# A three-stage token kernel: other max-plus shares, first operands loaded early, aggregate moved back, Wd product over seven units

## The chip, the cores and the metric

The kernel runs on one core of a Trainium2 chip. A core has TensorE (PE, matrix products into PSUM), VectorE (DVE), ScalarE (ACT), GpSimd (POOL) and SyncE (SP, which here only issues DMAs), and 16 DMA engines. The metric is the device time of one execution in microseconds (us). Before the change it is 14235.34 us, the median of three runs from 14231.41 to 14237.79.

## The reference, cut to what matters

x has 64 x 256 = 16384 tokens of 256 numbers. A GNN layer comes first, an FFN second, each with a layernorm ahead and a sum with its input behind:

```
x = x + gnn(layernorm(x), adj)
    agg = eps * x + adj @ x                     # 64 blocks of 256 x 256
    h   = silu(rmsnorm(agg @ W1 + b1))          # 1024 hidden
    out = h @ W2 + b2
x = x + ffn(layernorm(x))
    t    = max over d of (x[:, d] + Wt[f, d]) + bt[f]         # max-plus, 256 d, 1024 f
    cvx  = max over 8 of (t * sl + of);  ccv = min over 8 of (t * sl + of)
    trop = s * cvx + (1 - s) * ccv
    out  = (g * trop + (1 - g) * gelu(x @ Wc + bc)) @ Wd + bd,   g = sigmoid(x @ Wg + bg)
```

## The kernel before, in words

Four stages stand one behind the other, with a barrier between them. `stage_prepare` lays out weights. `stage_gnn` runs 32 iterations of 512 tokens (4 tiles of 128). `stage_tropical` computes t, for all tokens and all 1024 f. `stage_ffn` does the rest in 16 tiles of 1024 tokens.

**GNN.** TensorE's work of an iteration stands in a written order (`step`, L538 on): the hidden products of iteration i (8 feature tiles, L507), the transposes of the next adjacency, the transposes of the norm of iteration i - 3, and then, interleaved, the projection of iteration i - 1 (four token tiles, L529, of eight products each), the sum of squares (L519) and the aggregate of iteration i + 1 (L481). The order is project 0, squares, project 1, aggregate, project 2 and 3. The aggregate writes the PSUM region that the transposed norm also uses, so it waits until VectorE has read that (`rest_done`, L738). ScalarE copies the aggregate (L582) ahead of its eight Silus (L638), and the next hidden products wait for the copy. SP loads x and adjacency two iterations ahead, stores x1, and stores the normed tokens three iterations late (`store_norm`): transposed (xT), differences of neighbours (dx), and the differences in three bf16 parts (dxs). Iteration i works on block i of the tokens.

**Max-plus.** The maximum over d is built as a running chain. The tokens are split in three shares, each worked by its own engine over all f. ScalarE has 6 blocks of 972 tokens: TensorE adds a difference to a running value in PSUM, ScalarE applies a Relu in place (L1117), 12288 passes in all. VectorE has 9 blocks of 990 tokens: TensorE adds the difference of two steps, VectorE takes the maximum with a row from HBM, broadcast to 128 partitions (L1141), 9216 passes in all. GpSimd has the remaining 1642 tokens: for each of 256 d and two halves of f it does two adds of 2 x 1642 elements (L1016) and four limits of 1642 (L1021), and at the end of each half it stores its four results (L1045). TensorE (`span`, L1061) feeds ScalarE and VectorE in one fixed order, four passes of the one to three of the other. Its moving operands `ax` and `vx` are blocks of dxs in SBUF; `load_first` brings their first block in at the start of the stage, from SP's and ScalarE's queues, with the operands' weights (`awt`, `vwt`). VectorE's blocks run from the end of the tokens to the front. SP keeps eight row buffers full (L922). GpSimd clears four output buffers (L999) before its first add, because the first unit already stores them.

**FFN.** A tile's work is cut into 8 units, one for each 128 f. In a unit ScalarE and VectorE work the 8 + 8 lines of cvx and ccv on t; part of it goes over TensorE, a chain of three `link`s (L1370) with a Relu of ScalarE (L1511) after each. Between the links TensorE does two products x @ Wc and x @ Wg into two PSUM slots (L1351), one to two units ahead of the unit whose lines are worked (`AHEAD` = 3 and `ahead` = f + 1 + k); ScalarE reads them with Gelu (L1454) and Tanh (L1450). After them TensorE does a share of the Wd product of the tile before (`down`, L1386): 64 products a tile, 11 a unit in units 1 to 6; the profile counts two records to a product. VectorE adds each pair of output tiles to x1 (`finish`, L1636) after units 2, 3, 5 and 6 (`TAKE`). Then SP stores the output, reloads x1 for the next tile and GpSimd adds the bias to it with an accumulating DMA (L1326). The last tile's Wd product runs after all units (`last_down`, L1429), and VectorE's last four additions (L1658) wait for it and for the bias.

Of the kernel before, what the change touches and what calls it, by code (L numbers as in the profile page):

```python
# [18 lines left out]
P = 128  # L19
# [15 lines left out]
A_WIDE, V_WIDE = 972, 990  # L35
# [27 lines left out]
def early(i):  # L63

    return isinstance(i, int) and i < 2


class Shared:
# [35 lines left out]
    def hold_weights(self, ctx):  # L104

        self.wt = ctx.enter_context(self.nc.sbuf_tensor("wt", [P, self.FT, self.D + 1], F32))
        self.cut = ctx.enter_context(self.nc.sbuf_tensor("cut", [P, self.FT, self.D // 2], F32))

        self.ax, self.vx = (ctx.enter_context(self.nc.sbuf_tensor(n, [P, self.D // UNIT, BANK], BF16))
                            for n in ("ax", "vx"))  # L110
        self.awt = ctx.enter_context(self.nc.sbuf_tensor("awt", [P, 2, UNIT, 2, P], BF16))
        self.vwt = ctx.enter_context(self.nc.sbuf_tensor("vwt", [P, 2, UNIT // 2, 2, P], BF16))

# [140 lines left out]
def stage_gnn(s):  # L254
# [11 lines left out]
    with ExitStack() as ctx:  # L266
# [84 lines left out]
        with nc.Block() as block:  # L351
            @block.sync
            def _(sp):
                def store(i, par):
                    sp.wait_ge(x1_done, i + 1)
                    sp.dma_start(ov[:, ds(i * TT, TT), :], x1[:, par]).then_inc(x1_out[par], 16)

                def load_x(i, par):
                    sp.dma_start(xin[:, par], xv[:, ds(i * TT, TT), :]).then_inc(ld_x[par], 16)

                def load_adj(i, par):
                    sp.dma_start(adj[:, par], av[:, ds(i * TT, TT), :]).then_inc(ld_a[par], 16)

                def step(i, hh, par):
# [11 lines left out]
                    if late(i):  # L376
                        store_norm(i - 3)

                def store_norm(j):
                    sp.wait_ge(xT_done, j + 1)  # L380
                    sp.dma_start(s.xT_d.rearrange("(c p) t -> p c t", p=P)[:, :, j * W:(j + 1) * W], nxT[:]).then_inc(n_out, 16)
                    sp.wait_ge(dxT_done, j + 1)
                    sp.dma_start(s.dx_d.rearrange("(c p) t -> p c t", p=P)[:, :, j * W:(j + 1) * W],
                                 ndx[:].rearrange("p (c w) -> p c w", w=W)).then_inc(n_out, 16)
                    sp.wait_ge(lo_done, j + 1)
                    for m in range(PARTS):
                        sp.dma_start(s.dxs_d[m].rearrange("(c p) t -> p c t", p=P)[:, :, j * W:(j + 1) * W],
# [67 lines left out]
            def _(pe):  # L455
# [82 lines left out]
                def step(i, hh, par):  # L538
# [9 lines left out]
                    if not is0(i):  # L548
                        project(i - 1, 1 - par, (1,))
# [4 lines left out]
                    if not is0(i):  # L554
                        project(i - 1, 1 - par, range(2, TT))
# [95 lines left out]
            def _(dve):  # L651
# [134 lines left out]
                assert FT > FINISH and FT == TT + 4  # L786
# [23 lines left out]
def stage_tropical(s):  # L810
# [28 lines left out]
    X_IN = 2 * 16  # L839
    PASSES = 2 * D  # L840
    A_SPAN, V_SPAN = 2 * 2 * D, 3 * 2 * NQ
    with ExitStack() as ctx:
# [15 lines left out]

        ax_in = [sem("t_ax_in0"), sem("t_ax_in1"), sem("t_ax_in2")]
        vx_in = [sem("t_vx_in0"), sem("t_vx_in1"), sem("t_vx_in2")]  # L860
        awt_in, vwt_in = [sem("t_awt_in0"), sem("t_awt_in1")], [sem("t_vwt_in0"), sem("t_vwt_in1")]
# [9 lines left out]

        def part_of(u):
            return 0 if u < 8 else 1 if u < NU - 1 else 2

        GROUP = (8, 7, 1)

        def halves(width):
            return (0, 0, BANK), (HALF, BANK, width)

        def load_first(eng, x, units, begin, width, arrived):  # L880

            u0, u1 = units
            k = part_of(u0)
            eng.sem_inc(arrived[k], (GROUP[k] - PARTS) * X_IN)
            for p0, lo, hi in halves(width):
                for m in range(PARTS):
                    of = s.dxs_d[m, u0 * UNIT:u1 * UNIT, begin + lo:begin + hi]
                    eng.dma_start(x[p0 + m * UNIT:p0 + (m + 1) * UNIT, u0:u1, 0:hi - lo],
                                 of.rearrange("(u j) t -> j u t", j=UNIT)).then_inc(arrived[k], 16)

        with nc.Block() as block:
            @block.sync
            def _(sp):
# [11 lines left out]

                def load_awt(n):

                    at = (n // NU % (FT // 2)) * D + n % NU * UNIT
                    for p0 in (0, HALF):
                        sp.dma_start(awt[p0 + SEL:p0 + ROWS, n % 2], s.ws_d[:, at:at + UNIT]).then_inc(awt_in[n % 2], 16)  # L910

                def load_vwt(n):
                    at = (n // NU % (FT // 2)) * NQ + n % NU * UQ
                    for p0 in (0, HALF):
                        sp.dma_start(vwt[p0 + SEL:p0 + ROWS, n % 2], s.wp_d[:, at:at + UQ]).then_inc(vwt_in[n % 2], 16)
# [22 lines left out]
                def unit(c, i, k):  # L938
# [8 lines left out]
                    load_vwt(Q * NU + u + 1)  # L947
                    if kk == 0:
                        load_awt(n + 1)
                    elif kk == 2:  # L950
                        load_awt(n + 2)
# [37 lines left out]
            def _(pool):  # L989
# [8 lines left out]
                for x in (*aout, *vout):  # L998
                    pool.memset(x[:], 0.0).then_inc(room_clear, 1)  # L999
# [125 lines left out]
            def _(dve):  # L1125
                dve.sem_inc(v_maxed, 2 * XR)
# [25 lines left out]
def stage_ffn(s):  # L1152
# [38 lines left out]
    DOWN_SLOTS = FT - 2  # L1191
# [3 lines left out]
    with ExitStack() as ctx:  # L1195
# [43 lines left out]
        AHEAD = 3  # L1239
# [20 lines left out]
        with nc.Block() as block:  # L1260
# [81 lines left out]
            def _(pe):  # L1342
                NB = W // BANK

                def product(n, w, f, par, slot, banks=range(NB), fresh=False):

                    if not fresh and banks[0] == 0:
# [8 lines left out]
                def product_ahead(i, f, par, k, banks=range(NB)):  # L1356

                    ahead = f + 1 + k
# [32 lines left out]
                def step(i, h, par):  # L1391
                    for f in range(FT):
                        if f == FT - 2 and not is_last(i):
                            pe.wait_ge(ld_xT[1 - par], (h + par) * 16 + 16)
                        if is0(i) and f == 0:

                            link(i, f, 0)
                            pe.wait_ge(ld_wc, 16)
                            product(1, wc, 0, 0, 1, fresh=True)
                            link(i, f, 1)  # L1400
                            product(2, wg, 1, 0, 0)
                            link(i, f, 2)
                            product_ahead(i, f, par, 0)
                        else:
                            link(i, f, 0)
                            product_ahead(i, f, par, 0, range(NB // 2))
                            link(i, f, 1)
                            product_ahead(i, f, par, 0, range(NB // 2, NB))
                            link(i, f, 2)
# [38 lines left out]
            def _(act):  # L1448
# [7 lines left out]
                def product_ahead(i, f, h, par, k):  # L1456

                    ahead = f + 1 + k
# [3 lines left out]
                    if k == 0:  # L1462
                        if ahead == FT and not is0(i):
                            act.wait_ge(o_ready, i * OQ)
                        gelu_of(ahead % FT, par if ahead < FT else 1 - par, 1)
                    else:

                        if f >= 2:
                            act.wait_ge(added[par][f % 2], h * ADDS + f // 2 * 16)
                        elif not is0(i):  # L1470
                            act.wait_ge(added[1 - par][f % 2], (h + par) * ADDS)
# [12 lines left out]
                def step(i, h, par):  # L1484
                    for f in range(FT):
# [31 lines left out]
                        if first:  # L1517
                            read_first(0)
                        link(1)
                        if first:  # L1520
                            read_first(1)
# [3 lines left out]
                        if first:  # L1525
                            read_first(2)
# [11 lines left out]

                def read_first(n):
# [154 lines left out]
```

## Time and profile before

| What | Value |
|---|---|
| Median of the runs | 14235.34 us |
| Profiled execution, time and span | 14235.59 us, 14233.8 us |
| Busy share of the span: PE, DVE, ACT, POOL | 73%, 97%, 94%, 76% |
| DMA: moved, mean rate | 3360.55 MB, 236 GB/s |
| FFN's first load goes out at | 12038.53 us |
| Max-plus's first load of GpSimd goes out at | 1255.83 us |

The profile shows one execution. Times in it are us from the span's start. A busy share is a mean over stages with different limits: VectorE's and ScalarE's high shares come from the max-plus stage. Rows of the timeline merge neighbouring instructions of one line, with their count; in brackets stands how long the engine was idle before and which instruction or DMA released it. The chain of waits follows the last instruction back to what released it.

### The profile page before, as it was taken

The numbers are of one execution on the slowest core, as the hardware profiler recorded it, in microseconds if no ns is written. First come the engines' busy times: TensorE is split into PE (matmuls) and PEld (weight loads), VectorE is DVE, ScalarE is ACT, GpSimd is POOL, SyncE is SP. The second block draws the span as 40 slices with busy tenths as digits, with TensorE's granted clock in tenths as the row PEclk, the third lists the DMA queues.
The fourth block names the chain that finished last, engine by engine and source line by source line (L and its number), as shares of the span: only waits on it lengthen the run. The fifth ranks groups of instructions, "written<-read, shape, count | busy, mean of one in ns | idle before, by whom it ended". The sixth has DMA issues, their size and how long they took to land. (4 is left out here: it accounts for less than half of the span.)

```text
span 14233.8 us, 230479 instructions
## 1 busy us (share of the span) xinstructions
PE 10419.8 (73%) x53084; PEld 3872.7 (27%) x53084; DVE 13773.6 (97%) x12827; ACT 13372.4 (94%) x15021; POOL 10835.8 (76%) x3921
## 2 busy tenths in 40 slices
PE   8996666666666666666666666666666666999999
PEld 5663111111111111111111111111111112444545
DVE  7887999999999999999999999999999998999999
ACT  5556999999999999999999999999999999999998
POOL 2336999999999999999999999999999910111111
PEclk9998999999999999999999999999999999999999
DMA  3225888888888888888888888888888876555555
GB/s 91 95 94 183 275 275 278 281 277 276 277 278 282 278 275 279 277 284 279 276 277 277 281 280 274 278 279 280 279 277 277 278 246 211 124 123 126 123 127 117
DMA packets 1098611, 3360.55 MB, mean 236 GB/s; under 512 B 123572, under 2 KB 349628, under 8 KB 1095490
## 3 DMA queue, kind: packets, MB, share of 16 engines
q1 hardware_dynamic: 971400, 2760.94, 59.4%
q0 software_dynamic: 124000, 587.15, 13.7%
q8 instruction: 458, 7.50, 0.2%
q10 hardware_dynamic: 2400, 2.07, 0.1%
q14 instruction: 353, 2.89, 0.1%
HBM read 3036.00 MB, written 163.79 MB: 225 GB/s over the span
## 5 line engine op out<-in xcount | busy, mean ns | idle before, releaser
L1117 ACT ACTIVATE t_achain<-t_achain 128x972 f32<-128x972 f32 x12240 | 10696.1, 1250 | 48.2 <-PE t_achain L1061 48.2
L1141 DVE SCALAR_TENSOR_TENSOR t_vchain<-t_row,cut,t_vchain 128x990 f32<-128x990 f32 x9144 | 10644.8, 1248 | 53.7 <-DMA t_row<-dx_scratch 49.7
L1061 PE MATMUL t_achain<-ax,awt 64*128 64x512 bf16 (+1 forms) x24576 | 4760.2, 376 | 3443.6 <-ACT t_achain L1117 3130.3
L1016 POOL TENSOR_TENSOR t_grun<-t_grun,t_grow 128x3284 f32<-128x3284 f32 x1020 | 6687.5, 6556 | 7.0
L1061 PE MATMUL t_vchain<-vx,vwt 64*128 64x512 bf16 (+1 forms) x18432 | 3617.8, 374 | 87.9 <-DVE t_vchain L1141 43.6
L1021 POOL TENSOR_SCALAR t_grun<-t_grun,wt 128x1642 f32<-128x1642 f32 x2040 | 3291.9, 1620 | 0.2
L1061 PEld LDWEIGHTS t_achain<-ax,awt 64*128 64x128 bf16 x24576 | 1177.6, 92 | 7737.5 <-ACT t_achain L1117 7678.8
L1322 POOL DMA_DIRECT2D f_cl<-f_gate x127 | 109.3, 861 | 1542.6 <-DVE f_gate L1570 1516.9
L1061 PEld LDWEIGHTS t_vchain<-vx,vwt 64*128 64x128 bf16 x18432 | 906.0, 93 | 1029.9 <-DVE t_vchain L1141 979.9
L1506 ACT ACTIVATE f_piece<-f_t,coef 128x1024 f32<-128x1024 f32 x768 | 920.9, 1232 | 6.6 <-DVE f_ccv L1602 6.6
L1370 PE MATMUL f_chain<-f_t,f_diag 128*128 128x512 f32 x1536 | 752.4, 613 | 154.5 <-ACT f_chain L1511 77.4
L430 POOL TENSOR_TENSOR g_sqa<-g_sq 128x512 f32<-128x512 f32 x32 | 40.6, 1268 | 656.6 <-ACT g_sq L618 656.6
L1351 PE MATMUL f_ps_h<-f_xT,f_wc 128*128 128x512 f32 x1024 | 485.1, 597 | 0.0
L1500 ACT ACTIVATE f_piece<-f_t,f_dif 128x1024 f32<-128x1024 f32 x384 | 460.7, 1233 | 19.6 <-DVE f_cvx L1622 18.7
L1351 PE MATMUL f_ps_h<-f_xT,f_wg 128*128 128x512 f32 x1024 | 460.4, 592 | 2.3 <-DMA f_wg<-in_L_ffn_Wg 2.3
L1315 POOL TENSOR_SCALAR f_diag<-ident,f_dif 128x128 f32<-128x128 f32 x16 | 10.1, 640 | 591.7 <-DVE f_rel L1557 591.7
L529 PE MATMUL g_ps_y<-g_w,g_h 128*128 128x256 f32 x2048 | 458.3, 380 | 0.0
L507 PE MATMUL g_ps_h<-g_agg,g_w 128*128 128x512 f32 x1024 | 451.6, 594 | 4.2 <-DVE g_h L753 2.7
L1370 PEld LDWEIGHTS f_chain<-f_t,f_diag 128*128 128x128 f32 x1536 | 290.2, 193 | 518.9 <-issue 261.8
L1386 PE MATMUL f_ps_o<-f_wd,f_cl 128*128 128x256 f32 x1920 | 429.1, 379 | 0.0
L529 PEld LDWEIGHTS g_ps_y<-g_w,g_h 128*128 128x128 f32 x2048 | 387.5, 190 | 64.8 <-issue 14.8
L618 ACT ACTIVATE g_sq<-g_h 128x512 f32<-128x512 f32 x256 | 161.1, 630 | 253.0 <-DVE g_h L753 248.2
(133 smaller groups left out, 6802.6 us busy)
## 6 DMA issues: line engine op xcount, KB each, us to landing
t_row<-dx_scratch SPq DMA_DIRECT2D x4608, 495.0 KB, 6.0
t_grow<-dx_scratch POOLq DMA_DIRECT2D x256, 1642.0 KB, 10.9
f_t<-t_scratch SPq DMA_DIRECT2D x128, 512.0 KB, 4.1
f_cvx<-f_ccv POOLq DMA_DIRECT2D x127, 512.0 KB, 6.4
f_cl<-f_gate POOLq DMA_DIRECT2D x127, 512.0 KB, 4.4
t_scratch<-t_vout SPq DMA_DIRECT2D x74, 495.0 KB, 4.9
vx<-dxs_scratch SPq DMA_DIRECT2D x576, 48.0 KB
vx<-dxs_scratch SPq DMA_DIRECT2D x576, 44.8 KB
```

The costliest lines, as they stand in the source:

```text
L507: mm = pe.matmul(ps_h[:, f % 2], w1[:, c, f * P:(f + 1) * P], agg[:, c], start=(c == 0), stop=(c == DH - 1))
L529: mm = pe.matmul(ps_y[:, t], h[:, par, f, t * P:(t + 1) * P], w2[:, f], start=(f == 0), stop=(f == FT - 1))
L1016: pool.tensor_tensor(grun[:, f:f + 2], old, src, ALU.add).then_inc(g_moved, 1)
L1021: pool.tensor_scalar(grun[:, f], grun[:, f], BIG, s.wt[:, half * GF + f, d + 1:d + 2], ALU.min, ALU.max).then_inc(g_maxed, 1)
L1061: mm = pe.matmul(chain[:, lo:hi], weights[p0:p0 + HALF], x[p0:p0 + HALF, 0:hi - lo], start=first, stop=True, skip_group_check=True)
L1117: act.activation(achain[g][:, 0:AW], achain[g][:, 0:AW], ACT.Relu).then_inc(a_relued, 1)
L1141: ins = dve.scalar_tensor_tensor(chain, row[:, r], cut, chain, ALU.max, ALU.max)
L1351: mm = pe.matmul(ps_h[:, slot, b * BANK:(b + 1) * BANK], w[:, c, f * P:(f + 1) * P], xT[:, par, c, b * BANK:(b + 1) * BANK], start=(c == 0 ...
L1370: mm = pe.matmul(chain[:, b * BANK:(b + 1) * BANK], diag[:, f, m], t[:, f % TR, b * BANK:(b + 1) * BANK], start=False, stop=True, skip_gro ...
L1386: mm = pe.matmul(ps_o[:, q % 2, k % OT], cl[:, par, f, k * P:(k + 1) * P], wd[:, f], start=(f == 0), stop=(f == FT - 1))
L1500: act.activation(piece[:, k % AR], ti, ACT.Relu, bias=dif[:, 2 * side + 1, f, p:p + 1], scale=dif[:, 2 * side, f, p:p + 1]).then_inc(piece ...
L1506: act.activation(piece[:, k % AR], ti, ACT.Identity, bias=s.coef[:, 2 * side + 1, f, p:p + 1], scale=s.coef[:, 2 * side, f, p:p + 1]).then ...
```

## The change

`A_WIDE` and `V_WIDE` go from 972 and 990 to 964 and 986, so GpSimd's share goes from 1642 to 1726 tokens. In the GNN iteration i now works on block (i - 2) modulo 32, and SP loads the first operands of the max-plus stage in iterations 12 to 15. The clears go from GpSimd to VectorE, and SP waits for them later. The aggregate goes behind project 2. In the FFN the products run one unit less ahead, and the Wd product is spread over units 1 to 7, ten products in each of the first six and four in the seventh; `TAKE` becomes 2, 4, 5 and 7.

```diff
-A_WIDE, V_WIDE = 972, 990
+A_WIDE, V_WIDE = 964, 986
...
+                def block_of(i):
+                    return (i - 2) % NI
...
                 def load_x(i, par):
-                    sp.dma_start(xin[:, par], xv[:, ds(i * TT, TT), :]).then_inc(ld_x[par], 16)
+                    at = block_of(i) * TT
+                    sp.dma_start(xin[:, par], xv[:, at:at + TT, :]).then_inc(ld_x[par], 16)
...
+                def max_plus_loads(n):
+                    sp.wait_ge(n_out, N_OUT * 4)
+                    begin = s.T - V_WIDE
+                    if n == 0:
+                        s.load_vwt(sp, 0)
+                        s.load_awt(sp, 0)
+                        s.load_first(sp, s.vx, (0, 8), begin, V_WIDE, s.vx_in)
+                    elif n == 1:
+                        s.load_first(sp, s.vx, (8, 15), begin, V_WIDE, s.vx_in)
+                    elif n == 2:
+                        s.load_first(sp, s.ax, (0, 8), 0, A_WIDE, s.ax_in)
+                    else:
+                        s.load_first(sp, s.ax, (8, 15), 0, A_WIDE, s.ax_in)
...
                     if late(i):
                         store_norm(i - 3)
+                    if 12 <= i < 16:
+                        max_plus_loads(i - 12)
...
                     squares(i)
                     if not is0(i):
-                        project(i - 1, 1 - par, (1,))
+                        project(i - 1, 1 - par, range(1, TT - 1))
                     if not last:
                         if late(i):
                             pe.wait_ge(rest_done, i - 2)
                         aggregate(i + 1, 1 - par)
                     if not is0(i):
-                        project(i - 1, 1 - par, range(2, TT))
+                        project(i - 1, 1 - par, (TT - 1,))
...
                     rows(b, passes, u * UQ)
-                    load_vwt(Q * NU + u + 1)
+                    if i == 0 and k == 0:
+                        sp.wait_ge(room_clear, 4)
+                    s.load_vwt(sp, Q * NU + u + 1)
...
-                load_vwt(0)
-                load_awt(0)
-                load_first(sp, vx, (0, 8), v_begin(0), VW, vx_in)
-                sp.wait_ge(room_clear, 4)
...
                 load_rows(0)
-                for x in (*aout, *vout):
-                    pool.memset(x[:], 0.0).then_inc(room_clear, 1)
...
-                load_first(act, ax, (0, 8), 0, AW, ax_in)
-                load_first(act, vx, (8, NU - 1), v_begin(0), VW, vx_in)
-                load_first(act, ax, (8, NU - 1), 0, AW, ax_in)
                 act.sem_inc(a_relued, 2)
...
             def _(dve):
+                for x in (*aout, *vout):
+                    dve.memset(x[:], 0.0).then_inc(room_clear, 1)
                 dve.sem_inc(v_maxed, 2 * XR)
...
-    DOWN_SLOTS = FT - 2
+    DOWN_SLOTS = FT - 1
...
-        AHEAD = 3
+        AHEAD = 1
...
-                    ahead = f + 1 + k
+                    ahead = f + k
...
-                        if f == FT - 2 and not is_last(i):
+                        if f == FT - 1 and not is_last(i):
                             pe.wait_ge(ld_xT[1 - par], (h + par) * 16 + 16)
...
                     if k == 0:
-                        if ahead == FT and not is0(i):
-                            act.wait_ge(o_ready, i * OQ)
-                        gelu_of(ahead % FT, par if ahead < FT else 1 - par, 1)
+                        if f == 0 and not early(i):
+                            act.wait_ge(o_ready, (i - 1) * OQ)
+                        gelu_of(f, par, 1)
```

`load_first`, `load_awt` and `load_vwt` move into `Shared` as they are: `load_first` issues six DMAs, of 16 partitions each. The first unit of the FFN had two more products ahead of the others and three reads of its own on ScalarE (`read_first`); it now has one read.

## Rows read from the trace of the kernel before

**Rows 1.** Timeline, max-plus end: start, duration (us), engine, line, instruction, count.

```profile
11445.34 2.21 POOL L1045 DMA_DIRECT2D t_scratch<-t_grun  x4 [0.30 <-POOL t_grun L1016]
...
12030.27 2.40 DVE L1139 SCALAR_TENSOR_TENSOR t_vout<-t_row,cut,t_vchain 128x990 f32<-128x990 f32 x2
...
12038.53 0.35 SPq L1278 DMA_DIRECT2D f_t<-t_scratch  x1
```

**Rows 2.** Timeline, max-plus passes of ScalarE and VectorE without a pause.

```profile
11979.00 51.04 ACT L1117 ACTIVATE t_achain<-t_achain 128x972 f32<-128x972 f32 x58
...
1317.53 12.82 DVE L1141 SCALAR_TENSOR_TENSOR t_vchain<-t_row,cut,t_vchain 128x990 f32<-128x990 f32 x11 [0.27 <-DMA t_row<-dx_scratch]
```

**Rows 3.** Timeline, max-plus start, GpSimd and VectorE; in brackets idle before, releaser.

```profile
1255.83 0.92 POOL L994 DMA_DIRECT2D t_grow<-dx_scratch  x1 [13.46 <-POOLq L351]
...
1278.26 7.08 DVE L1141 SCALAR_TENSOR_TENSOR t_vchain<-t_row,cut,t_vchain 128x990 f32<-128x990 f32 x6 [27.13 <-DMA t_row<-dx_scratch]
...
1310.22 7.03 DVE L1141 SCALAR_TENSOR_TENSOR t_vchain<-t_row,cut,t_vchain 128x990 f32<-128x990 f32 x6 [12.45 <-DMA t_row<-dx_scratch]
```

**Rows 4.** Waits of TensorE, GNN, 200:1170: total us, times, longest us.

```profile
PE g_ps_a L481 <- DVE n_xn L738: 22.1, 27, 0.9
```

**Rows 5.** Chain of waits, last FFN tile: start, us, what ran.

```profile
14151.61 1.72 PE f_chain L1370 x4
14153.33 3.43 PE f_ps_h L1351 x8
14156.76 4.75 PE f_ps_o L1386 x22
```

**Rows 6.** Chain of waits, first FFN tile, one unit apart.

```profile
12128.40 2.37 ACT f_piece L1500 x2
...
12143.82 2.38 ACT f_piece L1500 x2
```

**Rows 7.** Timeline, VectorE, first hidden tile of a GNN iteration.

```profile
1169.27 0.75 DVE L753 TENSOR_SCALAR g_h<-g_ps_h,b 128x512 f32<-128x512 f32 x1 [0.88 <-PE g_ps_h L507]
```

**Rows 8.** Groups of ScalarE, VectorE: count, busy us, mean ns, idle before.

```profile
L1117 ACT ACTIVATE t_achain<-t_achain 128x972 f32<-128x972 f32 x12240 | 10696.1, 1250 | 48.2 <-PE t_achain L1061 48.2
L1141 DVE SCALAR_TENSOR_TENSOR t_vchain<-t_row,cut,t_vchain 128x990 f32<-128x990 f32 x9144 | 10644.8, 1248 | 53.7 <-DMA t_row<-dx_scratch 49.7 <-PE t_vchain L1061 1.0 <-issue 0.6
...
L582 ACT ACTIVATE g_agg<-g_ps_a 128x512 f32<-128x512 f32 x64 | 38.2, 597 | 79.8 <-PE g_ps_a L481 79.8
L601 ACT ACTIVATE n_dx<-g_ps_a 128x1024 f32<-128x1024 f32 x32 | 32.7, 1023 | 5.5 <-PE g_ps_a L498 5.5
```

**Rows 9.** Groups of instructions of GpSimd.

```profile
L1016 POOL TENSOR_TENSOR t_grun<-t_grun,t_grow 128x3284 f32<-128x3284 f32 x1020 | 6687.5, 6556 | 7.0
L1021 POOL TENSOR_SCALAR t_grun<-t_grun,wt 128x1642 f32<-128x1642 f32 x2040 | 3291.9, 1620 | 0.2
...
L433 POOL TENSOR_TENSOR g_sqa<-g_sqa,g_sq 128x512 f32<-128x512 f32 x192 | 243.9, 1270 | 66.6 <-ACT g_sq L618 58.0
...
L1016 POOL TENSOR_TENSOR t_grun<-wt,t_grow 128x3284 f32<-128x3284 f32 x4 | 22.6, 5656 | 24.6 <-DMA t_scratch<-t_grun 14.9 <-DMA t_grow<-dx_scratch 9.7
...
L1315 POOL TENSOR_SCALAR f_diag<-ident,f_dif 128x128 f32<-128x128 f32 x16 | 10.1, 640 | 591.7 <-DVE f_rel L1557 591.7
```

**Rows 10.** DMA issues, whole span: count, KB each, median us to landing.

```profile
t_scratch<-t_grun POOLq DMA_DIRECT2D x8, 821.0 KB, 15.1
```

**Rows 11.** DMA issues from 14190 us to the end.

```profile
out_x<-f_x SPq DMA_DIRECT2D x1, 1024.0 KB, 6.7
f_x<-x_scratch SPq DMA_DIRECT2D x1, 1024.0 KB, 5.3
f_x<-bd POOLq DMA_DIRECT2D x1, 1024.0 KB, 9.8
```

**Rows 12.** Timeline, VectorE, last additions of the FFN.

```profile
14195.34 0.68 DVE L1636 TENSOR_TENSOR f_x<-f_ps_o,f_x 128x512 f32<-128x512 f32 x1
...
14228.00 0.69 DVE L1658 TENSOR_TENSOR f_x<-f_ps_h,f_x 128x512 f32<-128x512 f32 x1 [11.40 <-PE f_ps_h L1429]
```

More of the change, by code:

```diff
@@ L65, in early, with part_of, halves @@
     return isinstance(i, int) and i < 2
+GROUP = (8, 7, 1)
+X_IN = 2 * 16
+def part_of(u):
+    return 0 if u < 8 else 1 if u < 15 else 2
+def halves(width):
+    return (0, 0, BANK), (HALF, BANK, width)
 class Shared:
@@ L112, in hold_weights, with load_first, load_awt, load_vwt @@
         self.vwt = ctx.enter_context(self.nc.sbuf_tensor("vwt", [P, 2, UNIT // 2, 2, P], BF16))
+        self.ax_in, self.vx_in = ([ctx.enter_context(self.nc.semaphore(f"t_{n}_in{k}")) for k in range(3)]
+                                  for n in ("ax", "vx"))
+        self.awt_in, self.vwt_in = ([ctx.enter_context(self.nc.semaphore(f"t_{n}_in{k}")) for k in range(2)]
+                                    for n in ("awt", "vwt"))
+    def load_first(self, eng, x, units, begin, width, arrived):
+        u0, u1 = units
+        k = part_of(u0)
+        eng.sem_inc(arrived[k], (GROUP[k] - PARTS) * X_IN)
+        for p0, lo, hi in halves(width):
+            for m in range(PARTS):
+                of = self.dxs_d[m, u0 * UNIT:u1 * UNIT, begin + lo:begin + hi]
+                eng.dma_start(x[p0 + m * UNIT:p0 + (m + 1) * UNIT, u0:u1, 0:hi - lo],
+                              of.rearrange("(u j) t -> j u t", j=UNIT)).then_inc(arrived[k], 16)
+    def load_awt(self, eng, n):
+        nu = self.D // UNIT
+        at = (n // nu % (self.FT // 2)) * self.D + n % nu * UNIT
+        for p0 in (0, HALF):
+            eng.dma_start(self.awt[p0 + SEL:p0 + ROWS, n % 2], self.ws_d[:, at:at + UNIT]).then_inc(self.awt_in[n % 2], 16)
+    def load_vwt(self, eng, n):
+        nu, uq = self.D // UNIT, UNIT // 2
+        at = (n // nu % (self.FT // 2)) * (self.D // 2) + n % nu * uq
+        for p0 in (0, HALF):
+            eng.dma_start(self.vwt[p0 + SEL:p0 + ROWS, n % 2], self.wp_d[:, at:at + uq]).then_inc(self.vwt_in[n % 2], 16)
 def newton_rsqrt(dve, sh, n, var, root, done, at):
@@ L784, in step @@
                         lowest(i - 3)
-                assert FT > FINISH and FT == TT + 4
+                assert FT > FINISH and FT == TT + 4 and 2 * W >= max(A_WIDE, V_WIDE)
                 steps_late(dve, NI, step)
@@ L870, in v_begin @@
             return b * -VW + (T - VW)
[L872 to L889, printed above, removed]
         with nc.Block() as block:
@@ L1345, in product @@
                 def product(n, w, f, par, slot, banks=range(NB), fresh=False):
-                    if not fresh and banks[0] == 0:
+                    if not fresh and banks[0] == 0 and not (isinstance(n, int) and n < 2):
                         pe.wait_ge(h_read, n - 1)
@@ L1456, in product_ahead @@
                 def product_ahead(i, f, h, par, k):
-                    ahead = f + 1 + k
+                    ahead = f + k
                     if is_last(i) and ahead >= FT:
@@ L1517, in step @@
                         if first:
-                            read_first(0)
+                            act.wait_ge(h_ready, 1)
+                            gate_of(0, 0)
                         link(1)
-                        if first:
-                            read_first(1)
                         relu(2, 1, C1 - 1)
```

61 lines of the change are left out of this document (19 added, 42 removed).

## Prediction

> **What bounds the kernel now.** The kernel has four stages, each ended by a barrier, so each is judged by what ends last in it. I read the groups of instructions first, then the timeline at the two ends of the max-plus stage, the waits in the GNN, and the chain of waits in the FFN.
>
> Max-plus holds three quarters of the span. Its end is what the reader has to see: GpSimd issues the stores of its share at 11445.34, VectorE's last pass ends at 12030.27 + 2.40 = 12032.67, and the FFN's first load goes out at 12038.53 [rows 1]. GpSimd idles for nearly 590 us while the two other engines carry the end. ScalarE and VectorE keep step, four passes to three, because TensorE feeds both in one order. ScalarE paces them: 58 passes take 51.04 us and one lasts 1.25, so (51.04 - 1.25)/57 = 0.8735 us a pass, 3.494 a set of four, while VectorE, catching up after a stall, needs (12.82 - 1.25)/10 = 1.157, 3.471 for its three [rows 2, 8]. The sets number 12288/4 = 3072. The stage also starts badly: GpSimd's first load goes out at 1255.83, VectorE's first pass begins at 1278.26 and it stalls 12.45 us more at 1310, each time for a row from HBM [rows 3].
>
> In the GNN TensorE is all but full; its one repeated wait there is 22.1 us over 27 iterations, in front of the aggregate, for VectorE's remainder [rows 4]. In the FFN the chain runs over TensorE: three links of 1.72, two products of 3.43 and 22 records of Wd product at 4.75 make 16.77 us a unit [rows 5], while a unit without Wd product takes 12143.82 - 12128.40 = 15.42, set by ScalarE and VectorE [rows 6].
>
> **GNN: aggregate after project tiles 1 and 2.** By then the remainder is long read, so up to 22.1/27 = 0.82 us an iteration goes, in 28 iterations 23. What is late next is VectorE: it waits 0.88 us for the first hidden tile after its last work of an iteration [rows 7], so its own loop is only 0.88 shorter, and it covers the whole gain. ScalarE copies the aggregate later in the iteration and then loads its table, behind which the Silu waits; the next hidden needs that copy, and the last project tile still covers it. I take -20, bounds -23 and 0 (VectorE's loop already the limit). The 28 operand and weight loads go to SP's queue in four iterations, behind the norm stores and ahead of the next x1 store; inputs are loaded two iterations ahead and x1 has two buffers, so nobody waits. Uncovered, a late x1 store would hold VectorE's next-but-one finish. The wait added before those loads is for the norms of the first four iterations, stored by iteration 7, and the loads come at 12: it never holds SP. The block order moves no work.
>
> **Max-plus: start.** Gone from the start are 24 transfers of the first operands, which shared the DMA engines with the first rows. Still there are the rows, GpSimd's first load, and, new on VectorE, four clears. `sem_inc(v_maxed)` stands behind the clears, and SP's first row waits for it; I price a clear at no more than a pass of the same width, 4 x 1.157 = 4.6 us. The delay is now 1278.26 - 1255.83 + 12.45 = 34.9 us [rows 3]. Gain between 0 (rows alone are slow) and 34.9 - 4.6 = 30; I take 25, since what queued ahead of the rows is gone.
>
> **Max-plus: widths.** ScalarE: 512 to 1024 elements cost 0.597 and 1.023 [rows 8], 0.83 ns an element, so 8 fewer give 6.7 ns a pass and 12288 x 6.7 ns = 82 us. VectorE drops 4 elements (about 4 ns by its 1.157 us for 990): its three passes need 3.459 against ScalarE's new 3.467, so ScalarE still paces. With the start, VectorE ends 107 earlier.
>
> GpSimd gets 1726 instead of 1642 tokens: 1024 adds of 168 more elements and 2048 limits of 84 more. Adds: 6.556 at 3284 in place and 1.270 at 512 in place give 1.91 ns an element, +0.320; through the origin +0.335; from 512 to the add of a broadcast (5.656) +0.266 [rows 9]. Limits: 1.620 at 1642 in proportion +0.083; against 0.640 at 128 +0.054 [rows 9]; I take 0.070. So +328 + 143 = +471, bounds +383 and +515. From 1255.83 GpSimd took 10189.5 to its stores; with 471, and 17 for issuing and landing four stores (2.21 and 15.1 [rows 1, 10]), it ends 10678 behind the stage's start. VectorE ends at 12032.67 - 1255.83 - 107 = 10670 and needs 5.9 for stores and barrier [rows 1]: 10676. It is a dead heat; the later of two uncertain ends is worse than either, so I take 10680 for a stage of 12038.53 - 1255.83 = 10782.7: -103.
>
> The Trainium skill (GPSIMD Engine Reference, Elementwise side-by-side cycle accounting) speaks against this change: a two-input GpSimd operation costs about 2.6 cycles an element at 1.2 GHz, the two operands taking turns at one read port. By an estimate from that page the 168 elements would cost 0.364 us, GpSimd would end some 45 us later than I have it and last, and the kernel would take about 14,125. The trace shows 6.556/3284 = 2.0 ns an element [rows 9], less than the page's 2.17, so I keep the rows.
>
> **FFN.** Products run one unit less ahead. Their places among links and ScalarE's reads stay, so within a unit nothing shifts. The first unit loses two products in sequence, -6.9 [rows 5], which return in the last units beside other work. Wd product: 20 records in six units and 8 in the seventh. Five intervals a tile that TensorE sets shrink by 2 x 0.216 = 0.43; the sixth unit's two extra records and the seventh's eight (12.0 + 1.7 = 13.8 us) lie under the 15.42 of the other engines: 15 x 5 x 0.43 = -32. Worst bound 0, if VectorE's unit with an output addition were as long as TensorE's.
>
> The last addition of a tile moves a unit later, and at the very end nothing covers it: at 14195.34 it released store, reload of x1 and bias accumulate; one unit later it ends near 14212.3, then 6.7 + 5.3 + 9.8 lead to 14234, where VectorE's final additions began at 14228.00 [rows 11, 12]. That is +6, where the bound without it is about +2, the eight records. Two waits are new in place: ScalarE's Gelu of a tile's first unit waits for all Wd products of the tile before the last, ended a unit earlier on TensorE; SP's store of an output tile waits for the later addition, and behind it in SP's queue stand the next t tile, released at the same moment, and the x1 reload, which nobody needs for a unit. Sum -33; I take -30, as the later stores meet other transfers.
>
> **Sum.** 14235.6 (the profiled execution, 0.3 above the median) - 20 - 103 - 30 = 14,083. Its own range is 14,060 to 14,105.
>
> **Rivals.**
> 1. GpSimd ends last. Place: the add's row. For it: both costs in proportion, +515; against it: the smaller slope to 512. Its end is then 10722, the stage gains 61: 14235.6 - 20 - 61 - 30 = 14,125.
> 2. The FFN gives nothing: VectorE's 15.42 and its additions take over the units. For it: the margin under 16.34 is small; against it: the chain names TensorE. 14,113.
> 3. The change of loads doesn't do what it says: rows are the limit at the start even without the operands. For it: both stalls end on a row; against: those rows queued behind operands. Only 5 gained, 14,103, if GpSimd is not later.
> 4. Slower: the wider add falls into a costlier form. For it: two adds of one shape differ by 0.9 us (5.656 and 6.556) [rows 9]; against: 512 and 3284 lie on one slope. With another 0.9 on 1020 adds GpSimd ends 918 later: 14,083 + 914 = about 15,000. It decides for slower from about 0.15 us on an add beyond my 0.32.
>
> **How the numbers follow.** Forecast 0.46, rivals 0.27, 0.12, 0.06 and 0.04, and 0.05 for all gains in full (GNN 23, stage 112, FFN 39: 14,062). Range 14,055 to 14,145: it holds the forecast and rivals 1 to 3 with some of their spread. No change that this kernel's measurement can tell is within 0.2%, 28 us: 0.03, a heap of half gains. Faster 0.93, slower 0.04.
>
> **What would show it.** ScalarE's pass at 0.867 us; GpSimd's add at 6.88 and limit at 1.69; GpSimd's stores within 30 us of VectorE's last pass; VectorE's first pass some 10 us behind the first load and no second stall above 3; TensorE's wait for the remainder gone and an iteration 0.7 shorter; FFN units at 16.34; the final additions waiting for the bias. The prediction is wrong if the add grows by more than 0.35, if the sets stay above 3.48 us, or if FFN units stay at 16.7.

## The result, and the profile after

The changed kernel takes 14045.68 us (median) beside 14236.57 for the kernel before on the same chip: a ratio of 0.9865, with a 95% interval from 0.9849 to 0.9881. One of its four executions, 14328.75 us at a granted clock of 0.895 where the others have 0.99, is left out of that. The gain is 191 us. The prediction, 14,083, had a gain of 153, and the lower end of its range, 14,055, lay 9 us above the time.

The profiled execution took 14045.45 with a span of 14043.7. By the same cuts as before (GpSimd's first load, the FFN's first load, the end of the span) the gain of 190.1 splits like this:

| stage | before | after | change | predicted |
|---|---|---|---|---|
| up to max-plus | 1255.83 | 1227.01 | -28.8 | -20 |
| max-plus | 10782.70 | 10686.75 | -96.0 | -103 |
| FFN | 2195.27 | 2129.94 | -65.3 | -30 |

Max-plus first. The groups of the changed kernel that answer to [rows 8, 9] (line, engine, operation, tiles, count, busy us, mean ns, idle before):

```profile
L1143 ACT ACTIVATE t_achain<-t_achain 128x964 f32<-128x964 f32 x12240 | 10614.5, 1235 | 33.1 <-PE t_achain L1090 33.1
L1169 DVE SCALAR_TENSOR_TENSOR t_vchain<-t_row,cut,t_vchain 128x986 f32<-128x986 f32 x9144 | 10566.1, 1243 | 28.7 <-DMA t_row<-dx_scratch 25.4
L1045 POOL TENSOR_TENSOR t_grun<-t_grun,t_grow 128x3452 f32<-128x3452 f32 x1020 | 7026.6, 6889 | 7.0
L1050 POOL TENSOR_SCALAR t_grun<-t_grun,wt 128x1726 f32<-128x1726 f32 x2040 | 3434.7, 1690 | 0.2
```

ScalarE is 81.6 us less busy and waits 15.1 less: 96.7, the whole gain of the stage. GpSimd's add grew by 0.333 us and its limit by 0.070. The stage's end in the timeline (start, duration, engine, line) answers to [rows 1]:

```profile
11897.26 2.21 POOL L1074 DMA_DIRECT2D t_scratch<-t_grun  x4 [0.30 <-POOL t_grun L1045]
...
11905.05 2.39 DVE L1167 SCALAR_TENSOR_TENSOR t_vout<-t_row,cut,t_vchain 128x986 f32<-128x986 f32 x2
...
11913.76 0.35 SPq L1306 DMA_DIRECT2D f_t<-t_scratch  x1
```

GpSimd, 590 us early before, now stores 10 us ahead of VectorE's end. The start, which answers to [rows 3]:

```profile
1227.01 0.92 POOL L1025 DMA_DIRECT2D t_grow<-dx_scratch  x1 [13.45 <-POOLq L393]
...
1231.40 2.40 DVE L1169 SCALAR_TENSOR_TENSOR t_vchain<-t_row,cut,t_vchain 128x986 f32<-128x986 f32 x2 [0.74 <-DMA t_row<-dx_scratch]
1236.41 16.27 DVE L1169 SCALAR_TENSOR_TENSOR t_vchain<-t_row,cut,t_vchain 128x986 f32<-128x986 f32 x14 [2.62 <-DMA t_row<-dx_scratch]
1258.40 7.01 DVE L1169 SCALAR_TENSOR_TENSOR t_vchain<-t_row,cut,t_vchain 128x986 f32<-128x986 f32 x6 [5.71 <-DMA t_row<-dx_scratch]
```

In the GNN TensorE's timeline shows the aggregate (L548) between two project groups, with no idle time in brackets, where [rows 4] had 27 waits:

```profile
846.46 7.07 PE L596 MATMUL g_ps_y<-g_w,g_h 128*128 128x256 f32 x32
853.37 3.62 PE L548 MATMUL g_ps_a<-g_adjT,g_xn 128*128 128x256 f32 x16
856.82 3.62 PE L596 MATMUL g_ps_y<-g_w,g_h 128*128 128x256 f32 x16
```

In the FFN a unit that TensorE sets takes 16.33 us, where the records of [rows 5] made 16.77. But the largest single change is elsewhere. ScalarE begins each unit with one instruction (L1481 before, L1501 after), and the distance between two of these is a unit's length. The FFN is a loop over pairs of tiles, and at its five turns, from the second tile of a pair to the first of the next, that unit (from a tile's first beginning to its second) was far longer than its neighbours:

| turn | 1 | 2 | 3 | 4 | 5 |
|---|---|---|---|---|---|
| before, us | 21.90 | 21.70 | 21.72 | 21.75 | 21.66 |
| after, us | 17.49 | 16.92 | 17.42 | 17.31 | 16.92 |

VectorE's timeline at the first turn, before:

```profile
12590.94 1.23 DVE L1626 TENSOR_TENSOR f_ccv<-f_ccv,f_piece 128x1024 f32<-128x1024 f32 x1
12594.98 1.28 DVE L1600 SCALAR_TENSOR_TENSOR f_cvx<-f_t,coef,f_piece 128x1024 f32<-128x1024 f32 x1 [2.81 <-ACT f_piece L1500]
12600.90 1.28 DVE L1602 SCALAR_TENSOR_TENSOR f_ccv<-f_t,coef,f_piece 128x1024 f32<-128x1024 f32 x1 [4.64 <-ACT f_piece L1506]
```

and after:

```profile
12452.68 0.68 DVE L1646 TENSOR_TENSOR f_x<-f_ps_o,f_x 128x512 f32<-128x512 f32 x1
12455.60 1.28 DVE L1610 SCALAR_TENSOR_TENSOR f_cvx<-f_t,coef,f_piece 128x1024 f32<-128x1024 f32 x1 [2.24 <-issue]
12456.80 1.28 DVE L1612 SCALAR_TENSOR_TENSOR f_ccv<-f_t,coef,f_piece 128x1024 f32<-128x1024 f32 x1
```

Two stops became one. ScalarE's pieces, which the brackets before name, were there earlier (the two that L1600 and L1602 read had ended by 12592.09), so they are not the reason. The DMA view has a queue for code. Before, of the stretches 12593:12594 and 12599:12600 (packets, MB, share of 16 engines):

```profile
q14 instruction: 1, 0.01, 2.0%
...
q14 instruction: 1, 0.01, 1.9%
```

After, of 12453:12454:

```profile
q14 instruction: 2, 0.02, 4.0%
```

and of 12460:12461:

```profile
q14 instruction: 1, 0.01, 1.9%
```

Ahead of each resumption there is a load of code, though the view does not say for which engine. Before, two loads lay 6.1 us apart, one in each stop. After, the first stop has two packets, and another comes 6.4 us behind them. Written out on VectorE alone (e4_unroll, below), the kernel keeps one packet in that place (12452:12453) and has none in the 11 us behind it, at all five turns. So one of the two belongs to another engine, and VectorE seems to have two loads before and after; what is gone after is its stop for the second.

### The profile page after: what moved, and what is told of

Read it like the earlier page. It is cut to its first block and busy times, and to the rows that moved or that the text cites. A ratio compares the mean times of both kernels' runs of the same rounds, so it can differ in the third digit from the quotient of the medians.

```text
span 14043.7 us, 230479 instructions
## 1 busy us (share of the span) xinstructions
PE 10428.5 (74%) x53084; PEld 3894.0 (28%) x53084; DVE 13696.6 (98%) x12831; ACT 13287.5 (95%) x15021; POOL 11315.4 (81%) x3917
## 5 line engine op out<-in xcount | busy, mean ns | idle before, releaser
L1143 ACT ACTIVATE t_achain<-t_achain 128x964 f32<-128x964 f32 x12240 | 10614.5, 1235 | 33.1 <-PE t_achain L1090 33.1
L1169 DVE SCALAR_TENSOR_TENSOR t_vchain<-t_row,cut,t_vchain 128x986 f32<-128x986 f32 x9144 | 10566.1, 1243 | 28.7 <-DMA t_row<-dx_scratch 25.4
L1045 POOL TENSOR_TENSOR t_grun<-t_grun,t_grow 128x3452 f32<-128x3452 f32 x1020 | 7026.6, 6889 | 7.0
L1090 PE MATMUL t_vchain<-vx,vwt 64*128 64x474 bf16 (+1 forms) x18432 | 3638.2, 373 | 148.5 <-DVE t_vchain L1169 59.3
L1050 POOL TENSOR_SCALAR t_grun<-t_grun,wt 128x1726 f32<-128x1726 f32 x2040 | 3434.7, 1690 | 0.2
L1364 POOL DMA_DIRECT2D f_cvx<-f_ccv x127 | 108.8, 857 | 363.0 <-DVE f_ccv L1636 363.0
L1414 PEld LDWEIGHTS f_ps_o<-f_wd,f_cl 128*128 128x128 f32 x1920 | 364.8, 190 | 94.4 <-issue 50.2
```

The source lines that it names most:

```text
L1045: pool.tensor_tensor(grun[:, f:f + 2], old, src, ALU.add).then_inc(g_moved, 1)
L1050: pool.tensor_scalar(grun[:, f], grun[:, f], BIG, s.wt[:, half * GF + f, d + 1:d + 2], ALU.min, ALU.max).then_inc(g_maxed, 1)
L1090: mm = pe.matmul(chain[:, lo:hi], weights[p0:p0 + HALF], x[p0:p0 + HALF, 0:hi - lo], start=first, stop=True, skip_group_check=True)
L1143: act.activation(achain[g][:, 0:AW], achain[g][:, 0:AW], ACT.Relu).then_inc(a_relued, 1)
L1169: ins = dve.scalar_tensor_tensor(chain, row[:, r], cut, chain, ALU.max, ALU.max)
L1414: mm = pe.matmul(ps_o[:, q % 2, k % OT], cl[:, par, f, k * P:(k + 1) * P], wd[:, f], start=(f == 0), stop=(f == FT - 1))
```

## The experiments

Two theories for the turns. CODE: VectorE's second stop depends on where the loop's first instruction lies in its program; the change put four clears on VectorE in an earlier stage, and all later code moved by four. SCHEDULE: the FFN's new order removed it. The first four runs decide that, and split the gain into parts.

**e1_ffn**, the FFN part alone, with the lines that follow from its two sizes:

```
-    DOWN_SLOTS = FT - 2
+    DOWN_SLOTS = FT - 1
-        AHEAD = 3
+        AHEAD = 1
```

> The kernel before with the FFN part alone (products one unit less ahead, Wd product over seven units). The FFN stage went from 2195.3 us to 2129.9 in the changed kernel, 65.4 shorter; 22.7 of that lie at the five turns of its loop over tiles (each about 21.75 before, 17.21 after), where VectorE stops twice before (2.8 and 4.6 us) and once after (2.2). Theory CODE: VectorE's second stop at a turn comes from where its loop's first instruction lies in its program, and went because four clears were put on VectorE in an earlier stage. Without those clears both stops stay, the turns stay near 21.5, and the stage is 42 to 43 shorter: about 14,193. Rival SCHEDULE: the new order of products and additions at the turn removed it; the turns are 17.2 and the stage is 65 shorter: about 14,171.

Measured: 14191.41 beside 14237.33, ratio 0.9969 (0.9958 to 0.9981); FFN 2153.2 us, 42.0 shorter; turns 21.94 to 21.97. VectorE at a turn:

```profile
12576.88 0.68 DVE L1618 TENSOR_TENSOR f_x<-f_ps_o,f_x 128x512 f32<-128x512 f32 x1
12579.77 1.28 DVE L1582 SCALAR_TENSOR_TENSOR f_cvx<-f_t,coef,f_piece 128x1024 f32<-128x1024 f32 x1 [2.21 <-issue]
12585.95 1.28 DVE L1584 SCALAR_TENSOR_TENSOR f_ccv<-f_t,coef,f_piece 128x1024 f32<-128x1024 f32 x1 [4.90 <-issue]
```

Both stops are there with the new schedule, so SCHEDULE falls.

**e2_layout**, the kernel before with four instructions more:

```
+                for n in range(4):
+                    dve.memset(pad[:, n:n + 1], 0.0)
                 dve.sem_inc(alu_done, ENDS)
                 steps(dve, NI, step)
```

> The kernel before with four one-element clears (of a new, unused tile) in VectorE's program ahead of its FFN loop, and nothing else. They cost well under 1 us. CODE: the turns of the FFN's loop fall from about 21.75 to about 17.2 us and the kernel takes some 22 us less: 14,214. SCHEDULE: nothing changes, 14,236.

Measured: 14219.75 beside 14237.33, ratio 0.9988 (0.9978 to 0.9998); FFN 2173.7, 21.5 shorter (max-plus, untouched, was 8.4 longer in the profiled execution); turns 17.09 to 17.14. VectorE at a turn:

```profile
12596.92 1.23 DVE L1627 TENSOR_TENSOR f_ccv<-f_ccv,f_piece 128x1024 f32<-128x1024 f32 x1
12600.95 1.28 DVE L1601 SCALAR_TENSOR_TENSOR f_cvx<-f_t,coef,f_piece 128x1024 f32<-128x1024 f32 x1 [2.80 <-ACT f_piece L1501]
12602.15 1.28 DVE L1603 SCALAR_TENSOR_TENSOR f_ccv<-f_t,coef,f_piece 128x1024 f32<-128x1024 f32 x1
```

Four idle instructions (on `pad`, a new tile that nothing else uses) remove the second stop and leave the first: CODE. That a block of code ended between the loop's first pass (L1600) and its second (L1602), and ends ahead of both now, so that the next load comes while VectorE still has instructions to run, fits the rows; no view shows the blocks themselves, so this reason is not shown. The Trainium skill (Runtime: NRT & Kernel Launch, Instruction fetch mechanics) says that an engine's instruction memory is a small queue that is refilled in order, and that a taken branch to code outside it waits for a load. The trace agrees for the first stop, 2.8 us at the branch with its packet; the second, 4.6 us, lies in straight code behind it.

**e3_gnn**, the aggregate alone:

```
-                        project(i - 1, 1 - par, (1,))
+                        project(i - 1, 1 - par, range(1, TT - 1))
 ...
-                        project(i - 1, 1 - par, range(2, TT))
+                        project(i - 1, 1 - par, (TT - 1,))
```

> The kernel before with the GNN's aggregate moved behind project tiles 1 and 2, and nothing else. Theory RESTART: a wait of TensorE costs more than the idle time in front of the aggregate says (0.82 us an iteration), since the next group of matrix products also loses its overlap with the group before (0.16) and runs 0.07 longer; an iteration goes from 35.78 to 34.72, the kernel gains 28 to 29: 14,208. Rival OTHER: the aggregate alone gives the 0.82 us of the wait, 22, and the remaining 6 came from the changed order of blocks and loads: 14,214.

Measured: 14209.92 beside 14237.33, ratio 0.9981 (0.9971 to 0.999); max-plus begins at 1226.17, 29.7 earlier. The aggregate alone gives the stage's whole 28.8: RESTART. (The time alone, whose interval holds 14,208 and 14,214, does not decide.) What one wait cost is read from group to group. The aggregate in the kernel before:

```profile
835.16 3.69 PE L481 MATMUL g_ps_a<-g_adjT,g_xn 128*128 128x256 f32 x16 [0.88 <-DVE n_xn L738]
```

It begins 0.88 us behind the modelled end of its predecessor and takes 3.69. In the changed kernel, without a wait, it begins 0.16 ahead of that end (846.46 + 7.07 = 853.53 against 853.37) and takes 3.62. So a wait costs 0.23 more than the idle column says: 0.82 + 0.23 = 1.05 on the mean, and iterations went from 35.78 to 34.72.

**e4_unroll**, VectorE's FFN without a loop:

```
-                steps(dve, NI, step)
+                for i in range(NI):
+                    step(i, i // 2, i % 2)
```

> The changed kernel with VectorE's FFN program written out for all 16 tiles in place of a loop over pairs of tiles; the other engines keep their loops, and all work is the same. CODE: no turn, so VectorE's remaining stop (2.2 us at each of five turns) and what follows it in the next two units goes; each pair of tiles loses about 2 to 4 us, in all 11 to 18: 14,028 to 14,035. SCHEDULE (the stops come from the other engines' arrival at the turn): no change, 14,046.

Measured: 14035.09, ratio 0.9858 (0.9841 to 0.9874), 10.6 less than the changed kernel. Their intervals overlap, so the stage is the better witness: FFN 2122.1, 7.8 shorter than 2129.9. In the four other runs with the changed kernel's FFN (e8 to e11) it took from 2128.3 to 2135.2. VectorE has no stop at the first turn:

```profile
12451.59 0.68 DVE L1646 TENSOR_TENSOR f_x<-f_ps_o,f_x 128x512 f32<-128x512 f32 x1
12452.19 1.28 DVE L1610 SCALAR_TENSOR_TENSOR f_cvx<-f_t,coef,f_piece 128x1024 f32<-128x1024 f32 x1
12453.39 1.28 DVE L1612 SCALAR_TENSOR_TENSOR f_ccv<-f_t,coef,f_piece 128x1024 f32<-128x1024 f32 x1
```

What is left of the turn (17.55, 16.10, 17.27, 15.96 and 17.24 us) shows on TensorE, where four chain products take 3.54 us and others 1.88:

```profile
12448.10 1.88 PE L1398 MATMUL f_chain<-f_t,f_diag 128*128 128x512 f32 x4
...
12453.69 3.54 PE L1398 MATMUL f_chain<-f_t,f_diag 128*128 128x512 f32 x4 [1.99 <-ACT f_chain L1531]
```

**e5_load**, the early loads, the block order and the clears on VectorE alone:

```
-                load_vwt(0)
-                load_awt(0)
-                load_first(sp, vx, (0, 8), v_begin(0), VW, vx_in)
 ...
+                    if 12 <= i < 16:
+                        max_plus_loads(i - 12)
```

> The kernel before with the loads part alone: first max-plus operands loaded within the GNN, last blocks first, and the four clears on VectorE in place of GpSimd; widths, GNN order and FFN as before. The start's stalls should fall as in the changed kernel, where ScalarE's waits over the whole stage went from 48.2 to 33.1 us: 15 to 21 gained. CODE: the four clears also stand ahead of VectorE's FFN loop in its program, so the loop's turns fall from 21.75 to 17.2 us, 22 more: 14,194 to 14,200. Without that effect: 14,216 to 14,222.

Measured: 14197.31 beside 14242.56, ratio 0.9967 (0.9954 to 0.9979). Max-plus is 19.1 shorter and the FFN, which this edit does not touch, 17.9; its turns are 17.11 to 17.17. So 17.9 of the 45 us that the early loads seem to give come from the FFN, whose turns fell as in e2_layout: from the clears' place in VectorE's program.

**e6_width**, the shares alone (`A_WIDE, V_WIDE = 964, 986`).

> The kernel before with the shares 1726, 964 and 986 and nothing else. ScalarE's pass falls from 0.8735 to 0.8667 us (82 over 12288 passes). Theory PAIR: ScalarE and VectorE still end the stage, GpSimd's stores go out some 10 us ahead of VectorE's last pass; 80 to 83 gained: 14,154 to 14,157. Rival GPSIMD: its share, 481 longer, ends last and gives 10 or more of it back: 14,165 or above. The FFN's turns stay at 21.75.

Measured: 14160.78 beside 14242.56, ratio 0.9942 (0.9925 to 0.9959): 81.8. Max-plus is 10700.90, 81.8 shorter. GpSimd stores at 11927.96 and VectorE ends at 11948.57 + 2.39: PAIR. (That is 23 us ahead, where I expected 10.) The four parts sum to 45.9 + 27.4 + 45.3 + 81.8 = 200 against 191 for all together. By the stages that each touches, in the profiled executions, the sum is 42.0 + 29.7 + 19.1 + 17.9 + 81.8 = 190.5 against 190.1.

**e7_unroll_all**, as e4_unroll, for TensorE and ScalarE too.

> The changed kernel with the FFN programs of VectorE, TensorE and ScalarE written out for all 16 tiles (e4_unroll had VectorE's alone, 10.6 us less than the changed kernel). Theory CODE: TensorE's four chain products that took 3.54 us instead of 1.88 and ScalarE's 0.68 at a turn go too, and the units at the turns become 15.3: the five units still hold 7.6 us above that, so 14,027 to 14,031. Rival: these are meetings of transfers at a tile's start, and remain: 14,035.

Measured: 14036.6, ratio 0.9853 (0.9837 to 0.987): no faster than e4_unroll, where 14,027 to 14,031 was expected. The turns did become 15.30 to 15.32 and the FFN 2118.6, 3.5 shorter, but max-plus was 4.6 longer, for a reason that its end shows:

```profile
11900.38 2.38 DVE L1167 SCALAR_TENSOR_TENSOR t_vout<-t_row,cut,t_vchain 128x986 f32<-128x986 f32 x2
...
11905.23 2.22 POOL L1074 DMA_DIRECT2D t_scratch<-t_grun  x4 [0.30 <-POOL t_grun L1045]
...
11918.03 0.35 SPq L1306 DMA_DIRECT2D f_t<-t_scratch  x1
```

Here GpSimd ended 9 us later behind the stage's start than in the changed kernel and came last: its limits took 1693 ns in place of 1690, 5.2 us in all, its adds 1.4 more, its waits for loads and stores 2.8 more; the FFN began 12.8 us behind its stores. By that distance the changed kernel's GpSimd, 11897.26 + 12.8 = 11910.1, was hidden by 3.7 us. The dead heat is real, and either engine can come last.

**e8_v988** was to free GpSimd from that dead heat by 18 tokens (`A_WIDE, V_WIDE = 964, 988`).

> The changed kernel with VectorE's share at 988 instead of 986 tokens a block, and so GpSimd's at 1708: its stores go out some 100 us earlier (18 tokens of 5.72 us), VectorE's three passes need about 3.465 us against ScalarE's four in 3.467. Theory PAIR: ScalarE and VectorE end the stage in the changed kernel, GpSimd's stores being just hidden: the time stays within 5 us of 14,046. Rival GPSIMD: its last stores held the barrier there, and without them the FFN's first load goes out earlier by up to 10: about 14,036 to 14,040. If VectorE becomes the pace, some 5 to 15 are lost instead: 14,050 to 14,060.

Measured: 14531.82, ratio 1.0202 (1.0185 to 1.0219), 486 slower than the changed kernel, which no theory had. GpSimd's add, with 36 elements fewer, took 0.51 us more:

```profile
L1045 POOL TENSOR_TENSOR t_grun<-t_grun,t_grow 128x3416 f32<-128x3416 f32 x1020 | 7544.1, 7396 | 7.1
L1050 POOL TENSOR_SCALAR t_grun<-t_grun,wt 128x1708 f32<-128x1708 f32 x2040 | 3408.6, 1678 | 0.2
```

That is rival 4, the costlier form of the add, 18 tokens of GpSimd's share away from the change. The rows of both operands lie one behind the other, so a width sets their distance: 1642 and 1726 elements are 8 bytes over a multiple of 16, 1708 is a multiple. Three runs keep the width of 1726 and set the distance by itself:

```
+        GS = 1728
-        grow = sb("t_grow", [P, 2, GR, GW])
-        grun = sb("t_grun", [P, GF, GW])
+        grow = sb("t_grow", [P, 2, GR, GS])[:, :, :, 0:GW]
+        grun = sb("t_grun", [P, GF, GS])[:, :, 2:2 + GW]
```

The running maximum begins at element 2 of its row (8 bytes) in **e9_phase8**, as printed, at 0 in **e10_phase0** and at 1 (4 bytes) in **e11_phase4**.

> The changed kernel with GpSimd's operands laid out anew: rows of both 1728 elements apart (6912 bytes, a multiple of 16) and the running maximum begun 8 bytes into its row, so that the two operands of every add lie 8 bytes apart modulo 16; lengths, widths and work as in the changed kernel. Theory PHASE: with rows 6904 bytes apart (before: 6568) each add of a pair has one row at a distance of 0 and one of 8 modulo 16, and costs 2.0 ns an element; with 6832 bytes (e8_v988) both are at 0, and it costs 7.396/3416 = 2.165; so a row at 8 costs 2 x 1.996 - 2.165 = 1.83, the add takes 6.3 us in place of 6.89 and GpSimd's stores go out some 590 us earlier. The kernel itself stays at 14,036 to 14,046, since ScalarE and VectorE end the stage. Rival LENGTH (what counts is whether an add's length is a multiple of 4 elements): 6.89, no change. Rival STRIDE (rows a multiple of 16 bytes apart are costly): 7.47, some 14,640.

> The same with the running maximum begun at its row's start, so that all operands of an add lie at a distance of 0 modulo 16 bytes. PHASE: 3452 x 2.165 ns = 7.47 us an add, GpSimd ends the stage some 590 us later: about 14,640. LENGTH: 6.89 and 14,046. STRIDE: 7.47.

> The same with the running maximum begun 4 bytes into its row. PHASE, if any distance but 0 modulo 16 is good: 6.3 us an add; if only 8 is: 7.47, or a value between. LENGTH: 6.89.

Measured: 14045.15 (ratio 0.9862, 0.9845 to 0.9878), and in one run each 14643.86 and 14645.24. The add in e9_phase8, e10_phase0 and e11_phase4:

```profile
L1046 POOL TENSOR_TENSOR t_grun<-t_grun,t_grow 128x3452 f32<-128x3452 f32 x1020 | 6418.1, 6292 | 7.0
```
```profile
L1046 POOL TENSOR_TENSOR t_grun<-t_grun,t_grow 128x3452 f32<-128x3452 f32 x1020 | 7632.5, 7483 | 7.0
```
```profile
L1046 POOL TENSOR_TENSOR t_grun<-t_grun,t_grow 128x3452 f32<-128x3452 f32 x1020 | 7630.9, 7481 | 7.0
```

PHASE holds to 0.02 us, LENGTH and STRIDE fall: one length costs 6.29 or 7.48 us by where the running maximum begins. The limits, which read and write the running maximum alone, took 1.689, 1.692 and 1.690 us, and the first adds, whose other operand is one repeated column, 5.935 to 5.938. So its place counts only where it is read together with a row. That it is the distance to that row, and not the place itself in such an add, is argued: in these three runs every row begins at a multiple of 16 bytes. Of the distances tried 8 bytes is cheap, 0 and 4 are not; 12 was not tried, and why it is so stays open. In e9_phase8 GpSimd stored at 11288.42, 607 us earlier within the stage, and max-plus (10688.7) did not get shorter: ScalarE and VectorE end the changed kernel's stage.

**e12_best** puts together what the runs gave: e9_phase8's layout, e7_unroll_all's programs, and the freed time of GpSimd in new shares (`A_WIDE, V_WIDE = 958, 980`, rows `GW + 4` apart).

> The changed kernel with three things put together: GpSimd's operands 8 bytes apart modulo 16 (as in e9_phase8), the FFN written out on VectorE, TensorE and ScalarE (as in e7_unroll_all), and shares of 1816, 958 and 980 tokens. An add should take 3632 x 1.823 = 6.62 us and a limit 1.78; by e9_phase8's end (11288.42 - 1225.40 = 10063.0 behind the stage's start) and 5.83 us a token GpSimd's stores go out 10,588 behind it. ScalarE's pass should be 0.8617 us, VectorE's three passes 3.440 against 3.447: the pair ends 61 earlier than in the changed kernel, some 10,619 behind the start, so GpSimd is hidden by about 15. FFN 11.3 shorter (2118.6 us in e7_unroll_all, 2129.9). Together 14,046 - 61 - 11 = 13,974. If GpSimd ends last: 13,985 to 14,000.

Measured: 13969.05, ratio 0.9813 (0.9797 to 0.983), 77 less than the changed kernel and faster than both. Its end of max-plus:

```profile
11767.86 2.21 POOL L1075 DMA_DIRECT2D t_scratch<-t_grun  x4 [0.30 <-POOL t_grun L1046]
...
11843.79 2.38 DVE L1168 SCALAR_TENSOR_TENSOR t_vout<-t_row,cut,t_vchain 128x980 f32<-128x980 f32 x2
```

VectorE ends 10,621.0 behind the stage's start (10,619 expected), GpSimd's stores 10,542.7 (10,588 expected; the limit took 1.766 us and not 1.78, 29 us of that, and the add 6.612 and not 6.62, another 8): some room is left there.

## Why the prediction was wrong, step by step

**FFN -30: the step that failed.** It measured -65.3. The FFN's own edit gave 42.0 of that (e1_ffn); the rest came from the loop's turns, for which the sum had no term. They stood in the trace of before, five units of 21.7 among units of 15.4, and I had priced the four clears only by their own time on VectorE (4.6 us), not by where they put the code behind them. The turns gave 22.7 (in e2_layout four idle instructions gave 21.5); with them in the sum the time would have been about 14,060, inside the range. The rest of the step, by intervals: the first unit gave 6.4 (predicted 6.9). Of the eight intervals of a tile, the third to the seventh shrank by 0.43 to 0.45 each on the mean (0.43 predicted), 32.7 in all (32 predicted). The second gave another 9.4, unforeseen and uneven (from 1.1 longer to 3.4 shorter in a tile), and no run says why. The sixth unit's two extra records were not hidden: the eighth interval grew from 15.90 to 16.33, 6.1 in all, which the sum had at nothing. The remaining first intervals gave 3.2. The tail cost 2.9 in place of 6, and, as predicted, the final additions wait for the bias, which answers to [rows 12]:

```profile
14038.41 2.49 DVE L1668 TENSOR_TENSOR f_x<-f_ps_h,f_x 128x512 f32<-128x512 f32 x4 [14.09 <-DMA f_x<-bd]
```

**GNN -20, bounds -23 and 0.** The mechanism was right (the wait is gone, nothing took its place), the size was off: -28.8, beyond the bound. The bound took the idle column [rows 4] for the price of the wait; e3_gnn shows the price as 1.06 an iteration. What I held as the next limit, VectorE's 0.88 of slack [rows 7], did not come to pass. These 9 us too little and the 7 too much in max-plus all but cancel, which is luck; what is left of the miss is the FFN's.

**Max-plus start -25.** The direction was right, the size too large: 15 measured. VectorE's first pass stands 4.4 us behind GpSimd's first load (some 10 predicted) with further stalls of 2.62 and 5.71 (none above 3 predicted). Over the first 150 us ScalarE's waits fell from 40.0 to 17.9, but later in the stage they grew from 8.2 to 15.2, and VectorE's for a row there from 9.4 to 15.5, so 15 is left over the whole stage.

**Max-plus widths.** Right in every row: ScalarE's passes -81.6 (82 predicted), add 6.889 (6.88), limit 1.690 (1.69), GpSimd's stores 10,670 behind the start (10,661 by the sum), and a dead heat, with GpSimd hidden by 3.7 us. The four stores landed in 6.4 us, not the 15.1 of [rows 10]. The stage is 96 shorter in place of 103 because of the start.

**The rule of the Trainium skill** (GPSIMD Engine Reference, Elementwise side-by-side cycle accounting), 2.6 cycles an element, by estimate 2.17 ns at 1.2 GHz, was set aside for the rows' 2.0, rightly for these widths. e8_v988 and e10_phase0 show the page's figure (7.396/3416 = 2.165 and 7.483/3452 = 2.168), e9_phase8 shows 1.823. The rows' 2.0 fits a mean of the two ((1.823 + 2.168)/2 = 1.996), half the rows at each distance, and scaled to 1726 only because that width keeps it.

**Rivals.** Rivals 1 to 3 did not happen. Rival 4 did not either, but its weight of 0.04 rested on two widths on one slope, and e8_v988 shows that two more tokens in each of VectorE's blocks would have made it true, at 0.51 us an add where I had 0.9.

## What to carry to other kernels

List the units of a loop one by one before an edit: a unit that is longer only where the loop turns is a term of its own, and instructions added ahead of it on that engine can change it, as four did here. The idle column prices a wait of a pipelined TensorE too low by the overlap that is lost with it. Before a width of a GpSimd operation is changed, look at the byte distance of its operands, since the same add cost 19% more with the running maximum at its row's start than 8 bytes into it.

## What was not expected of the hardware

- VectorE stopped for 2.2 to 2.8 us at every turn of a loop of 541 instructions, and, in the kernel before and e1_ffn, for another 4.4 to 5.0 one pass later; four instructions ahead of the loop removed that second stop. Written out, the same work had no stop (15.30 to 15.32 us a unit in e7_unroll_all).
- A GpSimd add of two fp32 rows cost 1.82 ns an element with its operands 8 bytes apart modulo 16, and 2.17 at 0 and at 4.
- In the profiled execution of e7_unroll_all, where nothing of max-plus was edited, GpSimd ended 9 us later, mostly by limits 3 ns longer, and ended the stage in place of VectorE. Why is open.
